# Moving the first routing's products and picks inside an attention unit, and splitting the loads of the edge counts

### What does this kernel compute?

```python
x = x + _L0_gnn_ref(_layernorm(x, axis=-1), batch0, edge_index, L0_gnn_W)    # attention over edges, 8 heads
x = x + _L0_ffn_ref(_layernorm(x, axis=-1)[None], L0_ffn_gate_w, L0_ffn_w1, L0_ffn_w2, L0_ffn_w3, L0_ffn_n1, L0_ffn_n2)[0]
x = x + _L1_gnn_ref(_layernorm(x, axis=-1), L1_gnn_W, L1_gnn_b, L1_gnn_gamma, L1_gnn_beta, src, dst)
x = x + _L1_ffn_ref(_layernorm(x, axis=-1)[None], L1_ffn_w_gating, L1_ffn_gamma, L1_ffn_w1, L1_ffn_w2)[0]

def _L0_ffn_ref(x, gate_w, w1, w2, w3, n1, n2):          # 8 experts, the best 2 of each row
    logits = xf @ gate_w
    tk_logits, tk_idx = jax.lax.top_k(logits, K)
    gates = jax.nn.softmax(tk_logits, axis=-1)
    h1 = _rmsnorm(gelu(einsum('nd,edh->enh', xf, w1)), n1)
    h2 = _rmsnorm(gelu(einsum('enh,ehk->enk', h1, w2)), n2)
    expert_out = einsum('enh,ehd->ned', h2 + h1, w3)
    ...                                                    # sum of the two picked experts, weighted by the gates
def _L1_gnn_ref(x, W, b, gamma, beta, src, dst):
    h = x * rsqrt(deg_out)[:, None]
    agg = segment_sum(h[src], dst, num_segments=n)
    h = (agg * rsqrt(deg_in)[:, None]) @ W + b
    ...                                                    # layer norm, gelu
```

### Which lines change?

In TensorE's unit the logits and ranks are made before the turn of the output, and not after. VectorE adds the output and copies logits and ranks out of PSUM ahead of its first block of weights; the normed rows of a tile are made at the end of the unit that takes the statistics, instead of in the next unit, and the picks at the end of the unit too. TensorE's wait before it weighs the values is for the copied logits, no longer for the picks. On the sync engine, the eight tiles of counts, formerly two transfers of four tiles each (one issued when the last logits are made, one at the experts' tile 4), become eight loads of one tile each at every second turn of the experts' loop from turn 3 on; the load of the graph layer's weights goes from ahead of them to turn 19 of that loop.

```diff
@@ sync engine
             sp.wait_ge(S("o_made"), UNITS)
             for n_, dest in ((L0_ffn_n1, N1B), (L0_ffn_n2, N2B)):
                 sp.dma_start(dest, n_.rearrange("e h -> (e h)").partition_broadcast(128)).then_inc(S("nrm_in"), 16)
-            sp.wait_ge(S("ot_turned"), UNITS)
-            sp.dma_start(WG, L1_gnn_W.rearrange("(c p) n -> p c n", c=C)).then_inc(S("wg_in"), 16)
...
-            sp.wait_ge(S("log_made"), T)
-            for done in counts_out:
-                sp.wait_ge(done, 16 * T)
-            move(CS_A, counts_d[0:C * P, :].rearrange("(i p) d -> p i d", p=P), S("counts_in0"))
             sp.wait_ge(S("slot_made"), 1)
...
-            def load_counts():
-
-                move(CS_B, counts_d[C * P:2 * C * P, :].rearrange("(i p) d -> p i d", p=P), S("counts_in1"))
+            def load_counts(i):
+
+                if i == 0:
+                    sp.wait_ge(S("log_made"), T)
+                    for done in counts_out:
+                        sp.wait_ge(done, 16 * T)
+                move(counts_of[i], counts_d[i * P:i * P + P, :], S(f"counts_in{i // C}"))
...
             for t in range(MT0 + 2):
                 if t < MT0:
                     load_rows0(t)
-                if t == 4:
-                    load_counts()
+                if 3 <= t < 3 + 4 * C and t % 2:
+                    load_counts((t - 3) // 2)
+                if t == 4 * C + 3:
+                    sp.wait_ge(S("ot_turned"), UNITS)
+                    sp.dma_start(WG, L1_gnn_W.rearrange("(c p) n -> p c n", c=C)).then_inc(S("wg_in"), 16)
                 if t > 4:
                     store_rows0(t - 5)
@@ TensorE
                 if tile_at(u + 1, LOGITS_AT) is not None:
-                    pe.wait_ge(S("picked"), tile_at(u + 1, LOGITS_AT) + 1)
+                    pe.wait_ge(S("log_taken"), tile_at(u + 1, LOGITS_AT) + 1)
...
+            def output_bank_free(u):
+
+                pe.wait_ge(S("ot_moved"), min(u + 1, UNITS))
+                pe.wait_ge(S("x_added"), 2 * min(u, UNITS))
...
                     scores(u + 1, (0, 1))
+                if tile_at(u, LOGITS_AT) is not None:
+                    output_bank_free(u - 2)
+                    route_tile(tile_at(u, LOGITS_AT))
+                if tile_at(u, RANKS_AT) is not None:
+                    output_bank_free(u - 2)
+                    rank_tile(tile_at(u, RANKS_AT))
                 if 2 <= u < UNITS + 2:
                     turn_output(u - 2)
-                if tile_at(u, LOGITS_AT) is not None:
-                    route_tile(tile_at(u, LOGITS_AT))
-                if tile_at(u, RANKS_AT) is not None:
-                    rank_tile(tile_at(u, RANKS_AT))
...
-                    pe.wait_ge(S(f"counts_in{i // C}"), 32)
+                    pe.wait_ge(S(f"counts_in{i // C}"), 32 * C if i < 2 * C else 32)
@@ VectorE
+            def take_logits(i):
+
+                dve.wait_ge(S("log_made"), i + 1)
+                dve.tensor_copy(logits[:, i, :], bank(7, P, E0, 128)).then_inc(S("log_taken"), 1)
+
             def pick_two(i):
 
-                link(dve.tensor_copy(logits[:, i, :], bank(7, P, E0, 128)))
+                dve.wait_ge(S("log_taken"), i + 1)
                 link(dve.max(top[:, i, :], logits[:, i, :]))
...
                     negate_scores(u + 1, 0)
                     negate_scores(u + 1, 1)
-                if u < UNITS:
-                    move_block(u, DVE_BLOCKS[0])
-                if tile_at(u, LOGITS_AT) is not None:
-                    dve.wait_ge(S("log_made"), tile_at(u, LOGITS_AT) + 1)
-                if tile_at(u, RANKS_AT) is not None:
-                    dve.wait_ge(S("rank_made"), tile_at(u, RANKS_AT) + 1)
                 if 2 <= u < UNITS + 2:
                     add_output(u - 2)
+                if tile_at(u, LOGITS_AT) is not None:
+                    take_logits(tile_at(u, LOGITS_AT))
+                if tile_at(u, RANKS_AT) is not None:
+                    take_ranks(tile_at(u, RANKS_AT))
                 if tile_at(u, STATS_AT) is not None:
                     dve.wait_ge(S("x_added"), 2 * (u - 1))
                     row_stats(X, tile_at(u, STATS_AT))
-                if tile_at(u, ROWS_AT) is not None:
-                    normed_row(tile_at(u, ROWS_AT))
-                if tile_at(u, LOGITS_AT) is not None:
-                    pick_two(tile_at(u, LOGITS_AT))
-                if tile_at(u, RANKS_AT) is not None:
-                    take_ranks(tile_at(u, RANKS_AT))
+                if u < UNITS:
+                    move_block(u, DVE_BLOCKS[0])
                 if u < UNITS:
                     inverse_den(u)
                 if u + 1 < UNITS:
                     negate_scores(u + 1, 2)
                 if u < UNITS:
                     move_block(u, DVE_BLOCKS[1])
+                if tile_at(u, STATS_AT) is not None:
+                    normed_row(tile_at(u, STATS_AT))
+                if tile_at(u, LOGITS_AT) is not None:
+                    pick_two(tile_at(u, LOGITS_AT))
```

More of the change, by code:

```diff
@@ L235, in gnn_moe_kernel @@
             gate_in w1e_in w2e_in w3e_in nrm_in log_made mask_made rank_made gen_fold
-            picked rank_taken count_made rows_out0 rows_out1 rows_out2
+            picked log_taken rank_taken count_made rows_out0 rows_out1 rows_out2
             slot_made gate_step gate_exp xs_in0 xs_in1 xs_in2 xs_turned xs_moved h1_made g1_made
@@ L1464, in take_ranks @@
             def take_ranks(i):
+                dve.wait_ge(S("rank_made"), i + 1)
                 dve.tensor_copy(counted[:, (i + 1) % 2, :], bank(7, 126, 8, 136)).then_inc(S("rank_taken"), 1)
```

### What did one profiled run look like?

How to read it: one execution, slowest core, us unless ns; L and a number is a source line. 1 busy time by engine, 2 the same in 40 slices (tenths; PEclk the granted TensorE clock), 3 DMA queues, 4 the chain that set the end, 5 groups by cost and what they waited for, 6 DMA issues and landing times.

```text
span 1024.4 us, 16117 instructions
## 1 busy us (share of the span) xinstructions
PE 866.6 (85%) x5248; PEld 581.8 (57%) x5249; DVE 588.7 (57%) x1808; ACT 371.5 (36%) x673; POOL 196.4 (19%) x379
## 2 busy tenths in 40 slices
PE   6989999999999999999982499999299999607980
PEld 3565555547777777777771377776044474605650
DVE  6588889258787877777652155555362178620112
ACT  1234433446565665555650233333000111203430
POOL 5000000000012210122114021222581045340005
PEclk9999999999999999999996799999799999557995
DMA  8548889971220151101059543332343403033326
GB/s 257 220 141 224 239 246 236 218 198 52 73 71 22 46 191 45 46 22 46 2 162 334 166 119 100 99 102 73 110 115 86 134 1 124 0 94 115 118 82 200
DMA packets 89460, 126.20 MB, mean 123 GB/s; under 512 B 39515, under 2 KB 48891, under 8 KB 89121
## 3 DMA queue, kind: packets, MB, share of 16 engines
q1 hardware_dynamic: 75936, 109.71, 36.0%
q0 software_dynamic: 13440, 15.43, 5.7%
HBM read 64.31 MB, written 60.75 MB: 122 GB/s over the span
## 4 chain that ended last, share of the span: by engine, by line
PE 75%; DVE 7%; issue 6%; DMA 4%; POOL 4%; ACT 3%; DVEq 0%; SPq 0%; POOLq 0%; ACTq 0%
PE ps L723 11%; PE ps L603 9%; PE ps L632 9%; PE ps L787 8%; PE ps L614 7%; PE ps L476 6%; PE ps L713 5%; PE ps L438 5%; PE ps L481 3%; PE ps L730 2%; PE ps L812 2%; DMA slots_d<-R_A,slot 2%; PE ps L707 1%; DVE R_A L1418 1%; POOL slots_d L1213 1%
## 5 line engine op out<-in xcount | busy, mean ns | idle before, releaser
L723 PE MATMUL ps<-R_B,R_A 128*128 x432 | 127.2, 438 | 1.3 <-ACT R_A L1007 0.8
L959 ACT ACTIVATE R_A<-R_A,neg_max 125x1250 f32<-125x1250 f32 x80 | 106.6, 1333 | 57.9 <-DVE neg_max L1418 57.9
L1418 DVE CUSTOM_DVE_ANT_0 R_A<-ps,R_B,neg_max 125x417 f32<-125x417 f32 (+1 forms) x160 | 97.8, 649 | 19.2 <-PE ps L603 19.2
L603 PE MATMUL ps<-R_B 64*125 64x417 f32 (+1 forms) x480 | 106.4, 544 | 1.5 <-ACT XN L904 1.5
L632 PEld LDWEIGHTS ps<-R_W,XN 125*64 125x64 f32 x1600 | 85.6, 136 | 26.7 <-issue 26.7
L614 PE MATMUL ps<-ident,R_A 125*125 125x125 f32 x800 | 100.0, 280 | 0.0
L632 PE MATMUL ps<-R_W,XN 125*64 125x125 f32 x1600 | 94.7, 272 | 3.3 <-DVE X L1446 1.9
L614 PEld LDWEIGHTS ps<-ident,R_A 125*125 125x125 f32 x800 | 94.9, 188 | 1.5 <-DVE R_W L1425 0.7
L723 PEld LDWEIGHTS ps<-R_B,R_A 128*128 128x128 f32 x432 | 78.8, 193 | 22.3 <-issue 14.9
L1327 DVE TENSOR_SCALAR R_B<-R_B 125x625 bf16<-125x625 uint16 x200 | 88.3, 442 | 0.0
L966 ACT ACTIVATE R_W<-ps 125x500 f32<-125x500 f32 x120 | 66.1, 585 | 51.0 <-PE ps L614 51.0
(11 more groups left out here) (245 smaller groups left out, 1310.9 us busy)
## 6 DMA issues: line engine op xcount, KB each, us to landing
slots_d<-R_B SPq DMA_DIRECT2D x9, 2304.0 KB, 10.9
R_B<-in_L_ffn_w_dram SPq DMA_DIRECT2D x28, 512.0 KB, 6.6
R_A<-slots_d SPq DMA_DIRECT2D x42, 256.0 KB, 2.7
slots_d<-R_A SPq DMA_DIRECT2D x27, 256.0 KB, 2.0
counts_d<-R_A SPq DMA_DIRECT2D x10, 546.9 KB
logs_d<-R_B SPq DMA_DIRECT2D x10, 546.9 KB
R_B<-logs_d SPq DMA_DIRECT2D x10, 546.9 KB
R_B<-counts_d SPq DMA_DIRECT2D x10, 546.9 KB
```

Source lines behind the costliest of these rows:

```text
L603: pe.matmul(bank(2 * h + g % 2, P, z - a), QT[r:r + DH, j, i * P:i * P + P], KT[r:r + DH, j, a:z], start=True, stop=True).then_inc(S("s_ma ...
L723: ins = pe.matmul(bank(b, TM, width), lhs[:, c * TM:c * TM + TM], flat[:, bass.ds(e * (n * width) + c * width, width)], start=c == 0, stop ...
L959: act.activation(SC[u % 2][h], SC[u % 2][h], ACT.Exp, bias=neg_max[:, 2 * (u % 2) + h:2 * (u % 2) + h + 1], scale=-1.0, accum_out=den[:, 2 ...
L1418: dve.tensor_tensor_reduce(SC[u % 2][h][:, a:z], bank(2 * h + g % 2, P, z - a), LNB[i % 2][:, a:z], -1.0, least if t else 3.0e38, ALU.add, ...
```

### What were the times without the change?

| what | value |
| --- | --- |
| median of 3 runs | 1029.12 us (1028.89 to 1035.88) |
| profiled execution | 1026.11 us, span 1024.4 us |
| PE busy | 866.6 us (85%) |
| DVE busy | 588.7 us (57%) |
| ACT busy | 371.5 us (36%) |
| POOL busy | 196.4 us (19%) |
| chain that ended last | PE 75%, DVE 7%, issue 6%, DMA 4%, POOL 4%, ACT 3% |

### Faster or slower?

The edit saved 1.6% of the run time.

The changed kernel takes 1015.36 us (median of four runs, 1009.37 to 1016.44), the kernel before 1029.9 us in the same comparison. The medians differ by 14.5 us. The ratio is 0.9841, with a 95% interval of 0.9808 to 0.9874, which is 16 us of 1029.9, with 13 to 20 us inside the interval. The forecast of 1010.5 us lay 5 us lower; its range of 1004 to 1019 us holds the time.

The account below looks back on a forecast made before the run. The prediction took TensorE to bound the attention and the last scatter to hold up everything after it. Gains of 6.6 + 1.1 + 10.7 = 18.4 us from 1029.1 gave 1010.7; it predicted 1010.5 us, between 1004 and 1019.

Parts of the forecast that it names:

- The waits inside the units: Attention: making normed rows one unit earlier removes TensorE's nine waits for them inside the units, 6.6 us.
- The picks: Attention: picks at a unit's end leave GpSimd's mask ready just before TensorE ranks, so nothing was charged.
- The last units' outputs: Attention's end: output added earlier and logits copied first remove one of two waits holding up the values, 1.1 us.
- The scatter: Last routing scatter: without counts and graph weights queued ahead, landing falls from 15.67 to about 5 us, removing about 10.7.
- The nine transfers in the experts' loop: Experts' loop: nine added transfers of 0.6 to 1 MB cause no stall, as rows are fetched two to three tiles ahead.
- The strongest rival: Experts' loop: row loads queue behind each transfer, TensorE stalls about 3 us each, clock falls; near 1041 us; slower: chance 0.03.
- The gap before the graph layer: Between experts and graph layer: the gap stays, with no gain or cost counted.

### Why was the prediction right, and which terms were mis-sized?

The changed kernel takes 16 us less (ratio 0.9841), and the main cause of this has two parts that add up. The last scatter of the routing no longer waits behind a transfer of 2.4 MB of counts, which is 9 to 10 us: with the new loads alone the landing fell from 15.67 to 6.40 us and the kernel took 7 us less, and with that one transfer put back into the changed kernel the landing was 14.96 us again. And TensorE's units of the attention lost most of their waits on VectorE, which is 7.7 us: with the new order of the units alone that stretch fell from 334.61 to 326.84 us, and the kernel took 8 us less. The forecast had 10.7 us for the first and 7.7 us for the second, 18.4 us in all; the two stretches together gave 17.4 us.

- **The waits inside the units, forecast 6.6 us.** The mechanism was right, the size was not. TensorE's nine waits for normed rows went from 6.6 to 1.4 us, so 5.2 us came off. The rows then no longer held it, but VectorE's first block of weights, which now follows the added output and has to leave its PSUM bank before the rows are turned into it. With the rows made in the next unit again, the waits were 5.6 us in all and the attention's stretch 4.2 us longer than in the changed kernel. A wait that ends on one releaser has a next one just behind it, and the forecast took the whole wait for its gain.
- **The picks, forecast as no change.** The forecast looked only at what late picks could cost. TensorE had stood 1.5 us in eight units at the place where it waited for them before it weighed the values, and that is gone. This made up for the rows' 1.4 us, so that the total for the attention came out right by luck, by two errors that cancel.
- **The last units' outputs, forecast 1.1 us.** Right: of two waits that made 1.9 us, one of 0.8 us is left.
- **The scatter, forecast 15.67 to 5 us.** Right in its mechanism and near in size: 5.93 us. But two things in the step were wrong. It named the graph weights as part of the backlog that holds the scatter. With these 1 MB put back ahead of the scatter, it landed in 6.16 us; with four tiles of counts put back and the weights deferred, in 14.96 us; with both ahead, in 14.95 us. The new place of the graph weights therefore earned nothing that these runs show. And it said that the queues drain at about 350 GB/s during the landing. They did so from 530 to 545 us, ahead of the scatter's issue; from 554 to 565 us the rates were 209 to 312 GB/s, and over the whole landing 3.58 MB moved, which is 228 GB/s. The price is not proportional to the bytes either: one tile of counts (0.61 MB) ahead cost 0.74 us, four (2.4 MB, in issues of 2187.5 and 253.9 KB, of which the forecast named the first) cost 9.03 us. These are single profiles, and landings with neither counts nor graph weights ahead differ by up to 0.47 us (5.93 and 6.40).
- **The nine transfers in the experts' loop, forecast as no stall.** Right: with the new loads alone the stretch from the first row load to the graph layer took 171.45 us, against 171.38 before. The strongest rival, 3 us of stall for each transfer, did not occur. The gap before the graph layer, forecast to stay, went from 17.37 to 17.28 us.
- **What the forecast did not have.** In the profiled execution the experts' stretch was 1.49 us longer, since the second tile's first product still ran at 1.2 GHz. Two other kernels with the same eight loads of counts and the same late load of the weights had 171.45 and 171.69 us, so these loads are not its cause; three of the eight profiles show it, with different loads, and what decides it is open. And the attention started 5.36 us later than in the profile of the kernel before, as TensorE paused and its clock halved in the first scores. That pause stood in all six variants that were profiled too, among them one whose attention code was that of the kernel before and one whose loads were, so neither part of the change is needed for it. It makes the two profiles differ by 10.3 us where the medians of the timed runs differ by 14.5. That most runs of the kernel before have the same pause is likely but not shown: seven of them had spans of 1028.6 to 1032.6 us, 4.2 to 8.2 us over the profiled one's 1024.4, and the only trace of this kernel is without it. If they have it, the 17.4 us less the 1.5 us of the slow second tile are 15.9 us, an estimate that agrees with the 16 us of the ratio.

The chain of the changed kernel shows the second tile's slow first product, 3.05 us at 568.96; in the kernel before it took 1.77 us (second fence):

```profile
562.29 3.79 PE ps L730 x8
...
568.96 3.05 PE ps L730 x8
...
574.64 1.76 PE ps L730 x8
```

```profile
580.67 1.77 PE ps L723 x8
```

Both runs start the experts at 1.2 GHz. The granted clock had fallen to 0.50 in the routing of the last tile (in the changed kernel TensorE was busy for 2.57 of the 6 us from 542 on), and then TensorE had no product for 13 us in the changed kernel and 23 us in the one before. The Trainium skill, page "TensorE: Matmul & The Clock Gate", section "What's actually happening", says that "the default state is throttled, and activity releases the throttle". The trace agrees: in the changed kernel the granted clock is 0.50 from 548 to 570 us and 1.00 from 572 us on, with products again from 560.40 us.

That a transfer issued by the sync engine holds up one issued by GpSimd is shown by the 14.96 us against 5.93. The Trainium skill, page "DMA: Bandwidth & Descriptors", section "Issuing engines are not separate DMA queues", says that transfers run on the same 16 DMA engines and interleave whichever engine started them. In the landing of 14.96 us the trace agrees for the last 10 us, in which the sync engine's queue moved 1.41 MB and GpSimd's 0.51 MB; in the first 5 us it shows no interleaving, as only the sync engine's queue moved bytes, 1.15 MB.

### What carries over to other kernels?

Before a transfer that everything waits for, look at which bulk loads were issued just ahead of it and when they are first read: here 2.4 MB that were first read 190 us later cost 9 us, and cost nothing in a stretch whose tiles had slack. Price a backlog by a run, and not by its bytes at the highest rate of the view: here 0.64 to 0.92 MB that moved beside the scatter cost it at most 0.74 us, and 2.56 MB cost 9 us. And when a wait is removed, ask which releaser comes next: it takes back part of the wait.

### What was not expected of the hardware?

The landing of a scatter of one tile (two indirect DMAs of 125 rows of 2 KB) grew by 0.74 us with 0.61 MB of counts issued ahead of it and by 9.03 us with 2.4 MB, twelve times as much for four times the bytes; with 1 MB of graph weights, issued 9.4 us ahead of it and for the most part still to move (the sync engine's queue moved 0.92 MB during the landing, against 0.07 MB without them), it grew by 0.23 us, within the spread of landings without them. The 9.03 us are more than the 7 us that 2.4 MB take at 350 GB/s, as in that landing the two queues together moved 3.07 MB in 14.96 us, 205 GB/s. For the first 5 us GpSimd's queue moved nothing, while the sync engine's moved 1.15 MB; without the counts its first bytes moved 0.3 us after the issue. Why the scatter starts so late behind one transfer of four tiles and not behind one tile is open.

In the first scores of the attention, while the sync engine issued the loads of logarithms and counts (from 206.79 us on in the changed kernel), TensorE paused for 1.4 to 4.4 us without a releaser in seven of eight profiles, and ran at 1.2 GHz behind the pause; the attention then started 4.4 to 8.1 us later than in the one profile without it. What the pause waits for was not tried.
